# A two-layer graph attention kernel: two transposes moved from TensorE to DMA, and the norms' gain and shift moved from GpSimd to VectorE

### Which function is being tuned?

```python
# layer 0, per graph
q, k = src @ Wq + bq, src @ Wk + bk                    # by head
attn = softmax(q k^T / sqrt(32))
out  = sum over r in 0..3 of (attn * (adj == r)) @ (src @ Wv[r] + bv[r])
x1   = LN(src + out @ Wo + bo, g1, beta1)
x2   = LN(x1 + gelu(x1 @ W1 + b1) @ W2 + b2, g2, beta2)   # 1024 hidden
# layer 1, per graph, on x2
e    = leaky(q k^T, 0.2), masked where adj == 0
h    = softmax(e) @ (x2 @ Wv)
o    = LN(h, g1, b1)
out  = LN(concat(o, x2) @ Wffn.T, g2, b2) + x2
```

### Which lines change?

Six things change together.

1. x is not transposed on TensorE any more. ScalarE copies x from SBUF to float16 rows (`x_rows`, high), GpSimd writes the low rows, and one DMA transpose (128 x 1024 float16, 256 KB) brings both halves into xT0. x has three buffers in place of two; x + bo is made in place, and `xbo` goes.
2. The rows of layer 1's attention after their norm (o1) go the same way: high rows by ScalarE, low rows by GpSimd, one DMA transpose into oT1.
3. That norm's gain g1 is multiplied into the transposed Wffn once, ahead of the loops; b1 times Wffn becomes a bias row, split in two, that TensorE adds as one more product (ones x `w_bias`, 512 columns) ahead of the last product.
4. Gain and shift of y0, f and w are applied on VectorE by two fused instructions (`scalar_tensor_tensor`) for each graph: (rows - mean) x gain in place in PSUM, then rows x rstd + shift into SBUF (for w the second adds x2 + b2, and makes the output). GpSimd's passes for them go, as do the tiles `y0`, `f` and `w_n`; the sums are kept in the PSUM banks of the products.
5. The order of every engine's step is written anew, with new banks; `DEPTH` is 7.
6. SyncE has the two new transposes in its queue.

The core of the diff. Of the step functions the new order is shown; the old one stands in the kernel above.

```diff
-DEPTH = 8
+DEPTH = 7
+XR = 3
...
+    ("o0_0", 2, 1, "o0_added", 2, 1),
+    ("s0_0", 4, 0, "p0_lo", 4, 1),
+    ("s0_1", 1, 0, "p0_lo", 4, 2),
+    ("o0_1", 5, 1, "o0_added", 2, 2),
+    ("f", 6, 2, "x2_ready", 1, 1),
+    ("v0_0", 4, 0, "v0_lo", 4, 1),
+    ("v0_3", 1, 0, "v0_lo", 4, 4),
+    ("y0", 2, 1, "x1_ready", 1, 1),
+    ("w", 4, 4, "out_ready", 1, 1),
...
-        for c in range(2 * KC):
+        for c in range(KC):
+            nc.scalar.activation(b1_cols[:, c], ident[:], ACT.Identity, scale=0.0, bias=b1_col[:, c:c + 1]).then_inc(s_fold, 1)
+        for c in range(KC):
+            act.wait_ge(s_ffnT, c + 1)
+            nc.scalar.activation(unscaled[:, c], bank[c][:, 0:D], ACT.Copy).then_inc(s_fold, 1)
+            nc.scalar.activation(staged["wffn_g"][:, c], bank[c][:, 0:D], ACT.Identity,
+                                 scale=g1_col[:, c:c + 1]).then_inc(s_fold, 1)
+        act.wait_ge(s_fold, 3 * KC)
...
+            last = nc.tensor.matmul(bank[2 * KC][:, 0:D], b1_cols[:, c], unscaled[:, c], start=(c == 0), stop=(c == KC - 1))
+        last.then_inc(s_ffnT, 1)
...
+        def transpose_x(m):
+            sp.wait_ge(S["xT0_lo"], m + 1)
+            if past(m):
+                sp.wait_ge(S["v0_ps"], 4 * m)
+                sp.wait_ge(S["q0_ps"], m)
+                sp.wait_ge(S["k0_ps"], m)
+            transpose_rows(xT0, x_rows, S["xT0_in"])
+
+        def transpose_attention_1(m):
+            sp.wait_ge(S["oT1_lo"], m + 1)
+            if past(m):
+                sp.wait_ge(S["w_ps"], m)
+            transpose_rows(oT1, o1_rows, S["oT1_in"])
...
         def steps(n):
+                transpose_probs_1(n - 6, 1)
+                store(n - 7)
+                transpose_attention_1(n - 6)
                 transpose_probs_0(n - 2, 0)
                 load_adj0(n - 1)
+                transpose_x(n - 1)
                 transpose_probs_1(n - 5, 0)
+                transpose_probs_0(n - 2, 1)
+                load_adj1(n - 3)
                 load_x(n)
...
         def last_product(m):
             u = m % 2
             bank_free("w", m)
-            pe.wait_ge(S["oT1_lo"], m + 1)
+            pe.wait_ge(S["oT1_in"], 16 * m + 16)
             x2_transposed(m)
+            nc.tensor.matmul(ps("w")[:], ones16[:], w_bias[:].unsqueeze(1).broadcast_to([P, G, D]), start=True, stop=False)
             for g in range(G):
                 last = products(ps("w")[:, g * D:(g + 1) * D],
                                 rows_of(wffn, oT1, g, slice(0, D)) + rows_of(wffn, xT1[u], g, slice(0, D), KC),
-                                first=True)
+                                first=False, final=(g == G - 1))
             last.then_inc(S["w_ps"], 1)
...
         def steps(n):
+                values_0(n - 1, 3)
+                values_1(n - 4)
+                transpose_x1(n - 2)
+                transpose_edges(n - 1)
+                queries_keys_1(n - 3, "q1", wq1)
+                hidden(n - 2, 0)
+                queries_keys_1(n - 3, "k1", wk1)
+                hidden(n - 2, 1)
+                hidden(n - 2, 2)
+                scores_1(n - 3)
+                hidden(n - 2, 3)
+                queries_keys_0(n, "k0", wk0)
+                queries_keys_0(n, "q0", wq0)
+                attend_1(n - 4, 0)
+                attend_1(n - 4, 1)
+                attend_0(n - 1, 0)
+                scores_0(n)
+                attend_0(n - 1, 1)
+                feed_forward(n - 2)
+                value_biases_0(n, (0, 1))
+                transpose_attention_0(n - 1)
+                values_0(n, 0)
+                values_0(n, 1)
+                value_biases_0(n, (2, 3))
+                output_projection(n - 1)
+                values_0(n, 2)
+                last_product(n - 4)
+                transpose_x2(n - 2)
...
         def x_high(m):
-            act.wait_ge(S["xT0_ps"], m + 1)
-            if past(m):
-                act.wait_ge(S["v0_ps"], 4 * m)
-                act.wait_ge(S["q0_ps"], m)
-                act.wait_ge(S["k0_ps"], m)
-            nc.scalar.activation(flat(xT0[:, 0]), ps("xT0")[:], copy).then_inc(S["xT0_hi"], 1)
+            u = m % XR
+            act.wait_ge(S[f"x_in_{u}"], landed(m, XR))
+            if past(m):
+                act.wait_ge(S["xT0_in"], 16 * m)
+            nc.scalar.activation(x_rows[:, 0], by_chunk(x_sb[u][:]), copy).then_inc(S["xT0_hi"], 1)
...
         def attention_high_1(m):
-            act.wait_ge(S["oT1_affine"], m + 1)
-            if past(m):
-                act.wait_ge(S["w_ps"], m)
-            nc.scalar.activation(oT1[:, 0], oT1_f[:], copy).then_inc(S["oT1_hi"], 1)
+            act.wait_ge(S["o1_normed"], 2 * m + 2)
+            if past(m):
+                act.wait_ge(S["oT1_in"], 16 * m)
+            nc.scalar.activation(o1_rows[:, 0], by_chunk(o1[:]), copy).then_inc(S["oT1_hi"], 1)
...
         def steps(n):
                 exp_1(n - 5, 0)
                 attention_half_0(n - 3, 0)
+                probs_high_1(n - 5, 0)
                 exp_0(n - 2, 0)
                 probs_high_0(n - 2, 0)
                 exp_0(n - 2, 1)
+                exp_0(n - 2, 2)
                 exp_1(n - 5, 1)
                 attention_high_1(n - 6)
+                probs_high_0(n - 2, 1)
+                attention_high_0(n - 3)
+                values_high_0(n - 2, 0)
+                probs_high_0(n - 2, 2)
+                probs_high_1(n - 5, 1)
                 exp_0(n - 2, 3)
                 probs_high_0(n - 2, 3)
+                exp_1(n - 5, 2)
+                probs_high_1(n - 5, 2)
+                values_high_0(n - 2, 1)
+                exp_1(n - 5, 3)
+                probs_high_1(n - 5, 3)
+                values_high_0(n - 2, 2)
+                x2_high(n - 4)
+                x1_high(n - 3)
+                values_high_1(n - 5)
+                values_high_0(n - 2, 3)
+                queries_keys_out_1(n - 4, "q1", q1)
+                gelu(n - 3, 0)
+                queries_keys_out_1(n - 4, "k1", k1)
+                gelu(n - 3, 1)
+                hidden_high(n - 3, 0)
+                hidden_high(n - 3, 1)
+                gelu(n - 3, 2)
+                hidden_high(n - 3, 2)
+                leaky_1(n - 4, 0)
+                leaky_1(n - 4, 1)
+                leaky_1(n - 4, 2)
+                leaky_1(n - 4, 3)
+                gelu(n - 3, 3)
+                x_high(n)
+                queries_keys_out_0(n - 1, "k0", k0, bk_col)
+                queries_keys_out_0(n - 1, "q0", q0, bq_col)
+                hidden_high(n - 3, 3)
...
+        def attention_normed_1(m):
+
+            _, mv, _, rs = ln["o1"]
+            dve.wait_ge(S["o1_rstd"], m + 1)
+            for g in range(G):
+                V_.tensor_scalar(o1[:, g], o1[:, g], mv[:, g, 0:1], rs[:, g:g + 1], ALU.subtract,
+                                 ALU.mult).then_inc(S["o1_normed"], 1)
+
+        def centred_gained(name, gain, m):
+
+            mv = ln[name][1]
+            dve.wait_ge(S[name + "_mean"], 2 * m + 2)
+            for g in range(G):
+                last = V_.scalar_tensor_tensor(rows_in(name, g), rows_in(name, g), mv[:, g, 0:1], gain[:],
+                                               ALU.subtract, ALU.mult)
+            last.then_inc(S[name + "_gained"], 1)
+
+        def scaled_added(name, to, added, m):
+
+            rs = ln[name][3]
+            dve.wait_ge(S[name + "_gained"], m + 1)
             dve.wait_ge(S[name + "_rstd"], m + 1)
             for g in range(G):
+                last = V_.scalar_tensor_tensor(to[:, g], rows_in(name, g), rs[:, g:g + 1], added(g), ALU.mult, ALU.add)
+            return last
+
+        def rows_x1(m):
+            if past(m):
+                dve.wait_ge(S["yT0_ps"], m)
+                dve.wait_ge(S["x1_plus_b2"], m)
+            scaled_added("y0", x1, lambda g: beta1_row[:], m).then_inc(S["x1_ready"], 1)
+
+        def rows_x2(m):
+            if past(m - 1):
+                dve.wait_ge(S["xT1_ps"], m - 1)
+                dve.wait_ge(S["x2_plus_b"], m - 1)
+            scaled_added("f", x2[m % 2], lambda g: beta2_row[:], m).then_inc(S["x2_ready"], 1)
+
+        def rows_out(m):
+            dve.wait_ge(S["x2_plus_b"], m + 1)
+            scaled_added("w", x2b, lambda g: x2b[:, g], m).then_inc(S["out_ready"], 1)
 
         def residual_0(m):
+            u = m % XR
             dve.wait_ge(S["y0_ps"], m + 1)
             dve.wait_ge(S["x_plus_bo"], m + 1)
+            V_.tensor_tensor(ps("y0")[:], ps("y0")[:], flat(x_sb[u][:]), ALU.add).then_inc(S["y0_added"], 1)
...
         def steps(n):
+                rows_out(n - 5)
+                by_edge_type(n - 1, 0, 0)
+                values_low_1(n - 4)
+                recip_0(n - 1)
+                by_edge_type(n - 1, 0, 1)
+                by_edge_type(n - 1, 1, 0)
+                max_1(n - 3, 0)
+                by_edge_type(n - 1, 1, 1)
+                recip_1(n - 4)
+                attention_scaled_1(n - 4)
+                statistics("o1", n - 4)
```

(59 more changed lines are left out.)

497 lines of the change are left out of this document (152 added, 345 removed).

### What does the profiler show before the change?

One profiled execution on the slowest core, in us unless ns is written; L12 is line 12 of the kernel. 1 busy time (PEld: TensorE's weight loads), 2 busy tenths in 40 slices (PEclk: granted clock), 3 DMA queues, 4 the chain that ended last, 5 costly groups with the idle time before them and its releaser, 6 DMA issues. The chain is left out here.

```text
span 2528.3 us, 83141 instructions
## 1 busy us (share of the span) xinstructions
PE 2430.5 (96%) x31496; PEld 1984.4 (78%) x31496; DVE 2122.6 (84%) x3730; ACT 2212.6 (88%) x6224; POOL 1925.9 (76%) x2126
## 2 busy tenths in 40 slices
PE   3899999999999999999999999999999999999984
PEld 2678888888888888888888888878888888888873
DVE  3788888888889888889888888888888888888863
ACT  4699999989989989989989989989989989999973
POOL 1477787787788778778778778778778778778774
PEclk9999999999999999999999999999999999999997
DMA  5234433533433433443442442442443443443332
GB/s 135 58 55 83 93 61 80 93 67 75 93 71 71 93 75 67 93 78 63 94 82 59 94 83 59 93 87 59 88 92 57 85 94 60 81 93 61 77 64 47
DMA packets 610636, 196.75 MB, mean 78 GB/s; under 512 B 539328, under 2 KB 609472, under 8 KB 610240
## 3 DMA queue, kind: packets, MB, share of 16 engines
q1 hardware_dynamic: 607072, 188.02, 38.5%
q10 hardware_dynamic: 3168, 3.41, 0.5%
HBM read 40.38 MB, written 16.78 MB: 23 GB/s over the span
## 5 line engine op out<-in xcount | busy, mean ns | idle before, releaser
L982 DVE TENSOR_TENSOR pm<-pT,bank 128x4096 f16<-128x4096 f16 x256 | 567.6, 2279 | 0.0
L459 PE MATMUL bank<-wv,xT 128*128 128x512 f16 (+1 forms) x2304 | 456.6, 344 | 0.0
L1172 POOL TENSOR_TENSOR h<-h_f,h 128x512 f16<-128x512 f32 x256 | 297.3, 1174 | 117.5 <-ACT h L730 117.5
L459 PE MATMUL bank<-yT,w 128*128 128x256 f16 x3072 | 356.8, 273 | 1.2 <-DVE yT L944 1.2
L754 ACT ACTIVATE bank<-bank,p_nmax 128x128 f32<-128x128 f32 x1024 | 353.9, 364 | 4.4 <-DVE p_nmax L968 4.3
L459 PE MATMUL bank<-w,h 128*128 128x256 f16 x3072 | 347.3, 273 | 2.8 <-POOL h L1172 2.8
L459 PEld LDWEIGHTS bank<-wv,xT 128*128 128x128 f16 x2304 | 225.2, 98 | 148.3 <-issue 0.5
L743 ACT ACTIVATE p<-p,p_nmax 128x128 f32<-128x128 f32 x1024 | 336.0, 437 | 1.3 <-DVE p_nmax L961 0.6
L459 PEld LDWEIGHTS bank<-yT,w 128*128 128x128 f16 x3072 | 295.1, 98 | 42.8 <-issue 1.6
L459 PEld LDWEIGHTS bank<-w,h 128*128 128x128 f16 x3072 | 296.5, 98 | 37.4 <-issue 2.9
L1172 POOL TENSOR_TENSOR p1h<-p,p1h 128x512 f16<-128x512 f32 x256 | 296.6, 1159 | 30.5 <-ACT p1h L784 30.4
(11 more groups left out here) (127 smaller groups left out, 5663.7 us busy)
## 6 DMA issues: line engine op xcount, KB each, us to landing
x_sb<-in_x_dram SPq DMA_DIRECT2D x64, 256.0 KB, 3.4
adj_i<-in_adj_dram SPq DMA_DIRECT2D x128, 128.0 KB, 2.8
out_dram<-x2b SPq DMA_DIRECT2D x64, 256.0 KB, 2.3
pT<-p0h SPq DMA_TRANSPOSE x128, 4.9
pT<-p1h SPq DMA_TRANSPOSE x128, 4.7
pm<-in_L_gnn_W_dram ACTq DMA_DIRECT2D x1, 1024.0 KB, 13.6
pm<-in_L_gnn_W_dram SPq DMA_DIRECT2D x1, 1024.0 KB, 16.9
h_f<-in_L_gnn_Wffn_dram SPq DMA_DIRECT2D x1, 512.0 KB, 10.3
```

The costliest lines, as they stand in the source:

```text
L459: last = nc.tensor.matmul(o, l, r, start=(first and k == 0), stop=(k == len(todo) - 1))
L982: V_.tensor_tensor(pm0[g][:, s], pT0[g][:, s].unsqueeze(1).broadcast_to([P, REL, HEADS, P]), edges[:, g].unsqueeze(2).broadcast_to([P, REL ...
L1172: return V_.tensor_tensor(to, source, high, ALU.subtract)
```

### How fast was the old version?

| | before |
|---|---|
| median of 3 runs | 2527.88 us |
| the profiled execution's own time | 2530.18 us |
| its span, first to last instruction | 2528.3 us |
| mean granted TensorE clock | 0.991 of full speed |
| DMA queue of SyncE, share of the 16 DMA engines' span | 38.5% |

### Faster or slower?

The edit saved 1.1% of the run time.

| | before | after |
|---|---|---|
| median, same chip | 2528.03 us (4 runs) | 2500.44 us (4 runs, 2496.36 to 2504.45) |
| ratio to before | | 0.9888 [0.9875, 0.99] |
| profiled execution | 2530.18 us | 2496.76 us |
| its span | 2528.3 us | 2495.0 us |
| DMA queue of SyncE, share | 38.5% | 46.8% |

Faster by 27.6 us; the forecast was 2487.4, 13 us further down. The changed kernel's times scatter more than those of before: two of its four runs lie near 2496.5 at a mean granted clock of 0.990 and 0.992, two near 2504 at 0.983 and 0.984.

A forecast was written before the change was run, and what follows sets the result against it. TensorE's own work was taken as the bound, gapless between 160 and 2360 us. From 2530.2 us, 45.5 less for 64 pairs and 5 more at the ends gave 2489.7, median 2487.4; range 2472 to 2502, 8 in 10 2472 to 2530.

The forecast's parts named there:

- TensorE's part: TensorE per pair: two transpose groups leave (0.93 us), one bias product comes (0.22 us); net 0.71 us less, period 36.96 us.
- SyncE and the DMA queue: SyncE's in-order queue: two new transposes, 1.4 to 2.8 us per issue, 4.0 to land; later issues delayed, latency just covered.
- the first rival: The DMA path of o1, or p0's second half behind x, comes late: 0.3 us per pair, 2507 us; chance 0.20.
- VectorE's part: VectorE per pair: xT's low half and normalizing of y and f leave, six fused pairs (4.0 us) come; 35.0 us.
- rival "two passes": VectorE's fused instruction takes two passes: 39.0 us of work per pair, 2618 us; chance 0.07.
- rival "VectorE the bound": VectorE's waits on ScalarE and GpSimd stay, giving a period of 38.6 us, 2592 us; chance 0.11.
- idle time thinly covered: VectorE keeps 2.0 us idle per pair, mainly for its 1.6 us wait on yT; each microsecond beyond costs 64 us.
- Fill and drain: Run's two ends: first x later (+4.2 us), last rows shorter (-3.5), last transposes slower; +5 us, bounds -5 and +20.
- The sum: Whole kernel: 2530.2 - 45.5 + 5 = 2489.7 us for the profiled execution, median 2487.4 us.

### Why was the prediction right, and where it was off?

**TensorE's part** was right to 0.01 us: 37.67 - 0.93 + 0.22 = 36.96 forecast, 36.97 measured in undisturbed pairs. The bias product's 0.22 is confirmed twice, start to start and by leaving it out (36.75). Put back as useless work, four transposes cost 0.44 to 0.47 us in the undisturbed pair; the price taken from the earlier trace rows was 0.44 to 0.49.

**SyncE and the DMA queue** is the step that failed. The prediction listed what stands behind x's transpose (p1's first half, p0's second, the two loads) and said that these issue up to 2.8 us later, but followed only p0's second half to its reader. It left out the last in the line, the second transpose of p1, which the loads stand in front of. The excess is 0.23 us x 64 = 15 us. It is of the kind of the first rival (a DMA path that comes late, 0.3 us per pair, 19 us), at a place that it didn't name. Showing that the cause is the order and not the load: 11.6 us came back when the order alone was changed, and the period went to 37.00.

Of the three places that I did watch, two held. The last product never waited for o1's transpose (forecast 0.8 us early; it landed in 3.0 instead of 4.0 us), and k0 not for x's after the second pair. The third was VectorE's masking pass behind p0's second half, for which I saw 0.5 to 3 us to spare: VectorE waits for it in 9 pairs between 320 and 2280 us, 4.0 us in all and 0.8 at most, and TensorE shows no loss from it. The issue of the two new transposes takes 1.23 us (medians), under my 1.4 to 2.8; xT landed in 3.4.

**VectorE's part** came out at 33.8 us per pair (1996.71 / 2200 x 37.20), forecast 35.0, as a sum of errors: a fused pair takes 0.78, not 0.67 us (six times +0.11); the normalizing of o1, left as it was, fell from 2.40 to 0.77 (-1.6); `neg_mask` fell from 0.61 to 0.29 (-0.3). 35.0 + 0.7 - 1.6 - 0.3 = 33.8. Both gifts fit GpSimd's relief, which I had counted only as GpSimd's own: in before two-input passes of GpSimd ran beside both (the rows at 1227.13 and 1221.00). For the normalizing a run shows it (503 to 900 ns with such a pass put back beside it), for `neg_mask` none does. GpSimd itself came out at 23.1 us per pair (forecast 23.3), ScalarE at 33.2 (32.3).
The rival "two passes" is out: a fused instruction costs 0.39 us start to start, where the rival decides from 0.50; each lasts 470 to 488 ns from its start to its end. The Trainium skill, page "Vector Engine (DVE) Microarchitecture Reference", section "Points that are easy to get wrong", gives half rate for two SBUF sources other than bf16; the trace agrees in so far as the form with one source in PSUM is not at half rate, and no run here had both in SBUF.
The rival "VectorE the bound" is out for the kernel as it is, since with SyncE's order mended VectorE's work is the same and TensorE is gapless. But "idle time thinly covered" was right: 1.4 us more cost 0.4 per pair. I had priced each microsecond beyond a cover of 2.0 us for all of VectorE; the runs show a cover for each operand, 0.85 us for the low half of x2, whatever VectorE's idle time is in sum.

**Fill and drain** were forecast at +5 us. Profiled execution against profiled execution: 2530.2 - 64 x 0.47 = 2500.1, measured 2496.8, so -3.3. TensorE's idle time shows where: +3.9 in the first stretch (forecast +4.2), -7.1 in the last (forecast -1). The +2.5 for the last pair's transpose was +0.6: the last product starts 10.0 us after the end of `attend_1` (2474.29 to 2484.26), in before 9.3 (2505.32 to 2514.66). From the end of the last product to the end of the span it takes 6.0 us against 9.1, -3.1 where -3.5 was forecast. The other 4.6 of the 7.1 us I have not traced.

**The sum.** Against the 2489.7 forecast for the profiled execution: +15.4 (0.24 us of period x 64, by the mean) - 8.3 (ends) = 7.1, and 2489.7 + 7.1 = 2496.8. The median lies 3.7 above that execution, where I put it 2.3 below: +6. So the 13 us are 7 between the terms and 6 of scatter between executions. The 7 are small by luck: the ends gave back half of what the late transpose took. With the ends as forecast, the median would have been near 2509, still inside the range for 8 in 10 but outside the narrow one of 2472 to 2502. That scatter stays with the order mended (2485.32 to 2492.18), and its cause was not tested.

### What carries over to other kernels?

When a transfer is added to an in-order issue queue, follow every issue behind it to its reader, down to the last of the back-to-back chain, and look for the queue's idle slot: work that is needed late (loads for the next step) belongs there, not ahead of a transpose that is awaited. Read the period pair by pair: here a floor that met the forecast with an excess above it was a late arrival, and a constant offset was work (the bias product) or a wait in every pair (VectorE's 1.4 us). Where a waits view names less than what is missing, compare starts with starts. And before calling an engine's idle time a cover, add a dose of useless work to it: here 1.4 us, in an engine with 3.4 us idle, cost 0.4 us per pair.
